# The low halves of x's squares at the end of GpSimd's second chunk

**Trace summary.** How to read it: one execution, slowest core, us unless ns; L and a number is a source line. 1 busy time by engine, 2 the same in 40 slices (tenths; PEclk the granted TensorE clock), 3 DMA queues, 4 the chain that set the end, 5 groups by cost and what they waited for, 6 DMA issues and landing times.

```text
span 287.4 us, 3915 instructions
## 1 busy us (share of the span) xinstructions
PE 265.1 (92%) x1182; PEld 214.3 (75%) x1182; DVE 206.6 (72%) x197; ACT 212.2 (74%) x224; POOL 224.7 (78%) x122
## 2 busy tenths in 40 slices
PE   1999999899979999899979997999979997999996
PEld 1996877688867887688857885788858885788885
DVE  0068598488676888688676868688667867698882
ACT  0524679577986799588977799579977799578771
POOL 5110887987889887997799797997799797997880
PEclk9999999799999999999999999999999999999999
DMA  7979874886458871886458672886368654850000
GB/s 142 197 168 209 199 164 96 201 186 146 94 117 197 178 164 37 198 187 153 111 117 201 146 164 65 202 197 148 82 145 201 145 129 100 198 123 0 2 0 0
DMA packets 31848, 39.58 MB, mean 138 GB/s; under 512 B 23248, under 2 KB 23392, under 8 KB 31712
## 3 DMA queue, kind: packets, MB, share of 16 engines
q1 hardware_dynamic: 29168, 38.42, 59.9%
q10 hardware_dynamic: 2448, 1.05, 1.9%
q0 software_dynamic: 224, 0.01, 0.1%
HBM read 5.91 MB, written 0.00 MB: 21 GB/s over the span
## 4 chain that ended last, share of the span: by engine, by line
POOL 36%; PE 22%; issue 22%; DVE 9%; ACT 7%; DMA 2%; DVEq 1%; POOLq 0%; ACTq 0%
POOL z_lo L268 23%; POOL z_hi L264 6%; POOL parts L251 6%; DVE z L398 6%; PE acc L600 5%; PE acc L596 4%; PE acc L597 4%; ACT sums L317 3%; PE acc L543 3%; PE acc L534 3%; ACT z_hi L323 2%; PE sums L525 2%; DMA x_all<-W 2%; DVE x_sum L388 1%; POOL parts L256 1%
## 5 line engine op out<-in xcount | busy, mean ns | idle before, releaser
L268 POOL TENSOR_TENSOR z_lo<-z,z_hi 128x1024 fp32r<-128x1024 f32 x64 | 153.6, 2408 | 33.7 <-ACT z_hi L323 31.2
L316 ACT ACTIVATE z_hi<-sums 128x1024 fp32r<-128x1024 f32 x64 | 65.7, 1027 | 51.7 <-DVE z L398 51.7
L403 DVE TENSOR_TENSOR z_lo<-sums,z_hi 128x1024 fp32r<-128x1024 f32 x64 | 78.1, 1221 | 35.8 <-ACT sums L317 34.8
L596 PE MATMUL acc<-z_hi,w_hi 128*128 128x512 f32 x256 | 102.2, 399 | 0.3 <-DVE w_lo L472 0.3
L597 PE MATMUL acc<-z_hi,w_lo 128*128 128x512 f32 x256 | 101.8, 398 | 0.0
L398 DVE TENSOR_TENSOR z<-sums,x_rep 128x1024 f32<-128x1024 f32 x64 | 78.0, 1218 | 21.8 <-PE sums L525 21.6
L600 PE MATMUL acc<-z_lo,w_hi 128*128 128x512 f32 x256 | 82.3, 403 | 11.9 <-POOL z_lo L268 11.9
L600 PEld LDWEIGHTS acc<-z_lo,w_hi 128*128 128x128 f32 x256 | 47.9, 191 | 27.2 <-POOL z_lo L268 17.3
L317 ACT ACTIVATE sums<-sums 128x1024 f32<-128x1024 f32 x64 | 65.5, 1024 | 0.0
L596 PEld LDWEIGHTS acc<-z_hi,w_hi 128*128 128x128 f32 x256 | 48.8, 191 | 11.6 <-DVE w_lo L472 0.6
L597 PEld LDWEIGHTS acc<-z_hi,w_lo 128*128 128x128 f32 x256 | 49.0, 191 | 11.1
(11 more groups left out here) (71 smaller groups left out, 111.9 us busy)
## 6 DMA issues: line engine op xcount, KB each, us to landing
x_rep<-x_all SPq DMA_DIRECT2D x128, 128.0 KB, 2.3
stack<-parts SPq DMA_DIRECT2D x128, 128.0 KB, 2.3
x_all<-x SPq DMA_DIRECT2D x8, 512.0 KB, 4.0
x_all<-W SPq DMA_DIRECT2D x1, 512.0 KB, 5.5
x_all<-W ACTq DMA_DIRECT2D x1, 512.0 KB, 9.3
x_all<-W ACTq DMA_DIRECT2D x1, 256.0 KB, 10.7
turns<-turns_in ACTq DMA_DIRECT2D x1, 256.0 KB, 10.4
rolls_f<-rolls_in SPq DMA_DIRECT2D x1, 128.0 KB, 10.5
```

The source lines that it names most:

```text
L268: nc.gpsimd.tensor_tensor(z_lo[:, s, t, :], z[:, s, t - AC, :], z_hi[:, s, t, :].bitcast(F32), ALU.subtract).then_inc(LO[t], 1)
L316: nc.scalar.activation(z_hi[:, s, t, :], bank, ACT.Square).then_inc(rounded, 1)
L403: nc.vector.tensor_tensor(z_lo[:, s, t, :], flat(sums[:, t, :, :]), z_hi[:, s, t, :].bitcast(F32), ALU.subtract).then_inc(LO[t], 1)
L596: nc.tensor.matmul(out(h), w_hi[:, t, :], cut, start=start, stop=False)
```

**Old kernel.**

| what | value |
|---|---|
| median of 3 runs | 288.26 us |
| the profiled execution's own time | 289.24 us |
| its span | 287.4 us |
| TensorE busy (weight loads apart) | 265.1 us, 92% |
| GpSimd busy | 224.7 us, 78% |
| ScalarE busy | 212.2 us, 74% |
| VectorE busy | 206.6 us, 72% |
| chain that ended last, GpSimd's share | 36% |
| chain that ended last, TensorE's share | 22% |
| granted TensorE clock, mean | 0.994 |

**Task.**

```python
def _cin_layer(W, b, xk, x0):
    return jnp.einsum('ohm,bhd,bmd->bod', W, xk, x0) + b[None, :, None]
h1 = _cin_layer(W1, b1, x0, x0)        # W1 (64, 32, 32)
h2 = _cin_layer(W2, b2, h1, x0)        # W2 (64, 64, 32)
h3 = _cin_layer(W3, b3, h2, x0)        # W3 (64, 64, 32)
stacked = jnp.concatenate([h1, h2, h3], axis=1)
pooled = stacked.sum(axis=2)
return pooled @ W_out + b_out          # x0 is r_x0 (512, 32, 64)
```

**Patch.** In GpSimd's loop the call that makes the low halves of the next granule's squares moves, within the second chunk (g == 1), from before the chunk's three operations to behind them. It is the same instruction with the same wait and the same signal.

```diff
                     n, s = QUADS * G + g + 1, (g + 1) % 2
                     if last and g == QUADS - 1:
                         continue
-                    if g == 1 and not last:
-                        sq_low(G + 1)
                     low_of(n, s, AC)
                     ad_high(n, s, first and g == 0)
                     low_of(n, s, AD)
                     if g == 0 and not last:
                         x_low(G + 1)
+                    if g == 1 and not last:
+                        sq_low(G + 1)
```

**After the run.** Run time went up by 1.6%.

The changed kernel takes 293.08 us (292.67 to 293.42, four executions) against 288.50 us of the kernel before on the same chip (four executions): 1.0155 times the time, 95% interval 1.0126 to 1.0184. The profiled execution took 292.67 us, its span is 290.9 us.

The account below looks back on a forecast made before the run. The roll's wait for the stack's fourth part, the squares' low halves, was to hold the loop of about 31.7 us; likely 0.15 us more per granule, 1 us in seven granules, gave 289.3 us, range 287.6 to 291.0.

Parts of the forecast that it names:

- prediction of no change: Whole kernel: 289.3 us, within 0.5% of before, chance 0.56; faster by over 0.5% 0.10, slower by over 0.5% 0.34.
- the wait for the products: Second chunk's head: GpSimd's 1.79 us wait goes, first low halves come 4.1 us earlier, TensorE's 1.72 us idle time goes.
- the gain of some 14 us: Next granule's roll: earlier products would let it start about 2.05 us earlier, near 150.1, seven times, 14 us.
- the last step: At the roll: TensorE's wait only moves there, start 152.2 to 152.5 against 152.18, 0 to 0.3 us more per granule.
- The way to a slower end: Landing and restarting TensorE at the roll take 0.4 us per granule more than the old slack: 291.1 us.
- two matmuls restarted cold: At TensorE's restart: with the later queue of transfers, part of the 0.4 us per granule that would give 291.1 us.

**Why the prediction of no change was wrong.**

The forecast was 289.3 us, in a range of 287.6 to 291.0: TensorE's wait inside the second chunk would go, and turn up again, about as long, at the next roll, the first matmuls that read the next granule's stack. Measured were 293.08 us, 1.55% above before.

- **That the wait for the products would go was right.** GpSimd starts the second chunk without the 1.79 us wait, and TensorE's wait for its low halves is gone from the trace.
- **That the gain of some 14 us would be lost at the next roll was right, in size too.** The forecast put the squares' low halves 4 us later, the landing 2.4 us behind them, and the roll 0 to 0.3 us behind its old place. In the trace the roll starts 2.40 us after the low halves end, and an undisturbed granule takes 31.87 us against 31.74. Counted from the start of the granule, which the trace has 0.49 us later than that of before, the low halves end at 149.80 and the roll starts at 152.20; the forecast had 149.8 and 152.2 to 152.5. With the fourth part of the stack copied from what was ready earlier, which leaves the squares' low halves out of the sums, the kernel took 0.946 of before and TensorE never waited in a granule; with the squares' low halves moved two operations further up than in the changed kernel, ahead of the chunk's cast, the whole work took 0.954. The gain was real and one transfer took it.
- **What failed is the last step, that the wait "only moves".** It took a wait of TensorE to cost its length wherever it lies, and did not ask what a longer one does: by its own figures the roll could start near 150.1 and would start at 152.2 to 152.5, a wait of 2.1 to 2.4 us for one of 1.72. In the traces the wait at the roll was 1.65 to 2.11 us, where the old one was 1.49 to 1.83 us, and behind it the granted clock fell in every second granule: 0.57 of full speed over 4 us, with matmuls 0.43 us apart (the 1.2 GHz level) where they are 0.23 us apart at 2.4 GHz. Such a granule took 33.07 us, 1.2 us more than its neighbours. In the profiled execution three of them are 3.6 us, and 0.13 us in each of seven granules is 0.9 us; less the 1.1 us of the one low granule in the trace of before, that is 3.4 us, and the two spans are 3.5 us apart. (The medians are 4.58 us apart.)
- **That this is the clock's doing, not the place's, two runs show.** With eight more matmuls in the gap, the roll waiting as before, all settled granules took 31.8 to 31.9 us at the whole clock and the time was 0.9992 of before (0.9972 to 1.0013), against 1.0155 without, on another chip. With the old order and a copy of 0.45 us more on GpSimd, so that the old wait grew to 1.87 to 2.25 us in its old place, the clock fell in five of seven granules and the time was 1.0273 of before.
- **The way to a slower end was named too small.** The forecast allowed 0.4 us a granule for a slower landing and "two matmuls restarted cold", to 291.1 us. Landing was on time; it was eight matmuls at the low level, not two.

The main cause of the measured outcome is thus: the change trades TensorE's wait for GpSimd's low halves for a slightly longer wait for the stack, so the expected 14 us stay away, and the longer wait brings TensorE down to 1.2 GHz in three of seven granules of the profiled execution, which costs 3.6 us there.

Rows of before already bore on it: the profiled execution's first granule took 32.84 us at a mean clock of 0.95, behind the longest of its seven waits for GpSimd's low halves, 1.83 us (start, length, [idle before, releaser]):

```profile
51.74 0.74 PE L600 MATMUL acc<-z_lo,w_hi 128*128 128x512 f32 x2 [1.83 <-POOL z_lo L268]
```

The Trainium skill, in the page "TensorE: Matmul & The Clock Gate", section "HAM oscillation — how this bites in real kernels", tells of a kernel in which TensorE waits for a transfer in every tile and starts every tile at the low clock. The trace agrees in kind, with a fall behind three of seven such waits (mean clock 0.95 in those granules), not behind each.

**What to carry to other kernels.**

When an engine's order is changed, list every reader of what is made later, with the transfer in between, and the time at which each reader wants it; here GpSimd's squares' low halves right behind the chunk's first low halves all but met both, and the kernel took 0.954 of the time before. A wait of TensorE can cost more than its length: look at the granted clock granule by granule, and count a wait that grows by tenths of a microsecond as a possible fall. Where a wait can't be avoided, give TensorE work in it, even repeated work: here eight matmuls in the gap kept the whole clock in all seven granules.

**What the hardware showed that was not expected.**

Falls were not tied to one length of wait. The clock fell behind waits of 1.94, 2.11 and 2.06 us of the changed kernel and kept behind one of 2.05 us; in the run with the longer old wait it fell behind 1.87 us and kept behind 2.05 us. In the changed kernel's settled granules falls and whole clock took turns, and behind a fall the next wait was the shorter one (1.81, 1.65, 1.71 us), as TensorE reached that roll 11.3 to 11.4 us after x's low halves had started, and otherwise 11.0 to 11.1 us. What decides in the single case these runs do not show.
